# First attention of a four-stage Trainium2 kernel: heads copied in two bf16 parts, probabilities as the stationary operand

## Chip, cores and metric

The kernel runs on all 8 cores of one Trainium2 chip. Each core works alone on 2 of the 16 sequences. The metric is the device time in microseconds of the slowest core.

## What is computed

```python
x = x + xattn0(layernorm(x), ctx, ctx, gamma)     # 8 heads over the 128 positions, tokens = the 256 columns
x = x + ffn0(layernorm(x))                        # 16 experts, top 4
x = x + xattn1(layernorm(x), ctx)                 # fp8-rounded projections, 16 heads
x = x + ffn1(layernorm(x))                        # causal attention, then 8 experts, top 2

def xattn0(q, k, v, gamma):                       # q, k, v: (B, 128, 256)
    qh, kh, vh = (t.reshape(B, 8, 16, 256) for t in (q, k, v))
    qk = einsum('bhdq,bhdl->bhql', qh, kh) / sqrt(16)
    return gamma * einsum('bhql,bhdl->bhdq', softmax(qk), vh).reshape(B, 128, 256)
```

Only the first line is touched by the change. Of each head, 16 of the 128 rows take part in the products, and the softmax runs over 256 columns.

## The kernel before

The program is one block in which each engine has its own list of instructions, joined by semaphores. The stages are, in order: the first attention (`layer0_attention`), the first mixture of experts (`moe` with tag b), the cross attention (tag c, with the context heads x before it), the causal attention (tag d), and the second mixture (tag e). A helper `ticks(steps, stages)` writes each engine's order out: at tick t it calls every stage function f for step t minus its lag. A core has B = 2 batches, a head and batch make one step, so the first attention has 16 steps.

In one step of the first attention (lines of the profile in brackets):

- VectorE makes `qm` from x: normalized, and masked to the 16 rows of the head by `head_mask` (L354).
- TensorE multiplies `qm` with the context `ctxn`, both fp32 and with all 128 rows, into one of 4 PSUM banks S (L430).
- VectorE takes the minimum over the 256 columns (L359); ScalarE exponentiates the two halves with the sums as a by-product (L404).
- VectorE takes the reciprocal of the sums (L366), and GpSimd multiplies the probabilities by it (L314).
- TensorE turns the four 128x128 blocks of the probabilities (L440), ScalarE copies them out of PSUM (L412), and TensorE multiplies them, as the moving operand of 256 columns, with the values of the head (`vT`, made by GpSimd at L308) as a stationary operand of 32 columns (L452).
- After each 4 heads VectorE adds gamma times the result to x (L375). The semaphore `x_ok` that it raises lets the mixture of experts begin.

TensorE's order in a tick is `scores` (lag 0), `turn` (lag 3), `weighted` (lag 4).

The weights of all later stages come as 60 chunks through a ring (`Weights`): `load` requests the upper bf16 part of a chunk, somebody negates it (`negate_on_vector` on VectorE in the first attention, ScalarE later), and `lower` requests a second transfer of the same chunk that is added to the negated part. GpSimd's queue issues all of them (L196 and L219). `BEFORE = 7` chunks are negated and lowered around the first attention. In the mixture b each step of TensorE (`project` at L646 with 24 matmuls, `down` at L683 with 12) uses one chunk, and each step but the `PAUSES` requests one. The tables `LOADS`, `LOWERS` and `NEGATES` say at which step of the later stages a chunk is requested.

`keep_clock` issues matmuls on zeros (L106): 9 at the start of the program, 8 after the first attention. The routing of the mixture b has matmuls of a 128x128 fp32 stationary operand with 16 moving columns (L628), and waits for the normalized x.

Of the kernel before, what the change touches and what calls it, by code (L numbers as in the profile page):

```python
# [17 lines left out]
P = 128  # L18
# [22 lines left out]
class Kernel:  # L41
# [22 lines left out]
    def load_small(self):  # L64
# [7 lines left out]
        self.first_in, self.FIRST, self.SMALL = self.sem("first_in"), 16 * 2, 16 * (len(names) - 2)  # L72
        assert names[:2] == ["head_mask", "gamma"]
# [4 lines left out]
        @self.block.sync  # L78
        def _(sp):
            for b in range(B):  # L80
                sp.dma_start(self.x[:, b, :], io["x"][:, b, :]).then_inc(self.x_in[b], 16)
                if b == 0:
                    for n in names[:2]:
                        sp.dma_start(self.small[n][:], io[n]).then_inc(self.first_in, 16)
                sp.dma_start(self.ctxn[:, b, :], io["ctx"][:, b, :]).then_inc(self.ctx_in[b], 16)
            for n in names[2:]:
# [50 lines left out]
class Weights:  # L137
# [10 lines left out]
    BEFORE = 7  # L148

    PAUSES = (4, 9, 14)  # L150

    LOADS = {
        "c": {**{u: [28 + u] for u in range(8)}, **{u: [27 + u] for u in range(9, 16)}},
# [4 lines left out]
        "c": {**{u: [24 + u] for u in range(12)}, 13: [36], 14: [37], 15: [38]},  # L158
# [4 lines left out]
        "c": {**{u: [25 + u] for u in range(11)}, 11: [36], 12: [37], 13: [38], 14: [39], 15: [40]},  # L163
# [84 lines left out]
def layer0_attention(k: Kernel, w: Weights, scope):  # L248
# [3 lines left out]
    PAIR = 2 * DQ  # L252
    SLOTS = 4
    HALF = P // 2
    STEPS = B * H
    FIRST = [0] + [b * H - 6 for b in range(1, B)]
# [4 lines left out]
    gamma, hmask = k.small["gamma"], k.small["head_mask"]  # L261
    rmask = sb("rmask", [P, H, B])
    qm = sb("qm", [P, SLOTS, D])
    vT = sb("vT", [P, DC, H, PAIR])
    nmax = sb("nmax", [P, SLOTS, DC])
    sums = sb("sums", [P, SLOTS, DC])
    rsum = sb("rsum", [P, SLOTS, DC])
    prob = sb("prob", [P, SLOTS, DC, D])
    probT = sb("probT", [P, 2, DC, D])
    S, PT, R = ps[:, 0:4, :], ps[:, 4:6, :], ps[:, 6:8, :]  # L270
    ctxn, x_in, ctx_in = k.ctxn, k.x_in, k.ctx_in
    (made, moments, pchain, rstd_ok, rmask_ok, q_ok, v_ok, scores_ok, min_ok, exp_ok, recip_ok, prob_ok,
     turned, evac_ok, pv_ok, x_ok) = mine = k.sems(
         "a", "made moments pchain rstd_ok rmask_ok q_ok v_ok scores_ok min_ok exp_ok recip_ok prob_ok turned evac_ok "
         "pv_ok x_ok", k.early)
# [4 lines left out]
    def _(pool):  # L280
        pool.memset(k.half[:], -0.5).then_inc(made, 1)
        pool.memset(ident[:], 0.0).then_inc(made, 1)
        pool.memset(vT[:], 0.0).then_inc(made, 1)
        pool.wait_ge(made, 3)
# [3 lines left out]
        def root(u):  # L288
            if u not in FIRST:
                return  # L290
            b = FIRST.index(u)
# [11 lines left out]

        def value(u):
            h, b = u % H, u // H
            if u >= H:
                pool.wait_ge(pv_ok, u - (H - 1))
            pool.tensor_copy(vT[:, :, h, h % 2 * DQ:(h % 2 + 1) * DQ],  # L308
                             k.ctxT[:, :, b, h * DQ:(h + 1) * DQ]).then_inc(v_ok, 1)

        def scale(u):
            s = u % SLOTS
            pool.wait_ge(recip_ok, u + 1)
            pool.tensor_tensor(prob[:, s], prob[:, s], rsum[:, s, :, None].to_broadcast([P, DC, D]),  # L314
                               ALU.mult).then_inc(prob_ok, 1)

        def load(u):
            if u < 2:
                w.load(pool, 2 + u)

        def fetch(u):
            n = u // 2 - 1
            if u % 2 == 0 and 0 <= n < w.BEFORE - 1:
                w.fetch(pool, n)

        def ctx_lower(u):
            if u == STEPS // 2:
                pool.wait_ge(k.ctx_hi, 1)
                pool.tensor_tensor(k.ctx2[:, 1], k.ctxT[:], k.ctx2[:, 0], ALU.subtract).then_inc(k.ctx_lo, 1)
        later = lambda u: root(u) if u else None  # L330
        ticks(STEPS, [(0, value), (0, later), (2, scale), (0, load), (4, fetch), (2, ctx_lower)])

    @block.vector
    def _(dve):
        def measure(u):

            if u not in FIRST:
                return
            b = FIRST.index(u)
# [5 lines left out]
        def query(u):  # L345
            h, b = u % H, u // H
            if h == 0:
                dve.wait_ge(rstd_ok, b + 1)
                dve.wait_ge(k.first_in, k.FIRST)
                dve.tensor_scalar(rmask[:, :, b], hmask[:], rstd[:, b:b + 1], None, ALU.mult).then_inc(rmask_ok, 1)  # L350
                dve.wait_ge(rmask_ok, b + 1)
            if u >= SLOTS:
                dve.wait_ge(scores_ok, u - (SLOTS - 1))
            dve.tensor_scalar(qm[:, u % SLOTS, :], x[:, b, :], mv[:, b, 0:1], rmask[:, h, b:b + 1],  # L354
                              ALU.subtract, ALU.mult).then_inc(q_ok, 1)

        def minimum(u):
            dve.wait_ge(scores_ok, u + 1)
            dve.tensor_reduce(nmax[:, u % SLOTS, :], S[:, u % SLOTS, :].rearrange("p (c l) -> p c l", c=DC),  # L359
                              AX.X, ALU.min).then_inc(min_ok, 1)  # L360

        def reciprocal(u):
            dve.wait_ge(exp_ok, u + 1)
            if u >= SLOTS:
                dve.wait_ge(prob_ok, u - (SLOTS - 1))
            dve.reciprocal(rsum[:, u % SLOTS, :], sums[:, u % SLOTS, :]).then_inc(recip_ok, 1)  # L366

        def update(u):
            h, b = u % H, u // H
            if h % 4 != 3:  # L370
                return
            dve.wait_ge(pv_ok, u + 1)
            n = h // 4
            rows = slice(n * HALF, (n + 1) * HALF)
            dve.scalar_tensor_tensor(out=x[rows, b, :], in0=R[rows, n, 0:D], scalar=gamma[rows, 0:1],  # L375
                                     in1=x[rows, b, :], op0=ALU.mult, op1=ALU.add).then_inc(x_ok, 1)

        def cross_scales(u):
            if u == STEPS // 2:
                k.cross.make(dve)  # L380

        def negate(u):
            n = u // 2 - 1
            if u % 2 == 0 and 0 <= n < w.BEFORE:
                w.negate_on_vector(dve, n)
            elif u == STEPS - 1:
                w.negate_on_vector(dve, w.BEFORE)
        ticks(STEPS, [(-1, measure), (-1, query), (0, minimum), (1, reciprocal), (1, cross_scales), (3, negate),
                      (5, update)])

    @block.scalar
    def _(act):
        def ctx_upper(u):
            if u == STEPS // 2:
# [3 lines left out]
        def exps(u):  # L398
            s = u % SLOTS
            act.wait_ge(min_ok, u + 1)  # L400
# [1289 lines left out]
```

## Time and profile before

| what | us |
|---|---|
| median of 3 runs | 416.36 |
| all runs | 416.36, 424.25, 399.71 |
| the profiled execution's own time | 402.19 |
| its span, slowest core (core 2) | 400.4 |
| spans of the 8 cores | 396.0 to 400.4 |
| last add to x of the first attention | begins at 50.55, takes 0.50 |
| first projection of the mixture b | begins at 56.31 |

PE is TensorE, PEld its loading of the stationary operand, DVE is VectorE, ACT is ScalarE, POOL is GpSimd and SP is SyncE. Times in the trace are in microseconds from the span's start, and durations marked ns are nanoseconds. A matmul's duration holds its way through the array too, so matmuls overlap: what a row of several takes from start to start is less than the sum of their durations. An fp32 matmul shows as two records, one for each pass. PEclk is the granted TensorE clock as a share of full speed, 1.00 for 2.4 GHz and 0.50 for 1.2 GHz.

### The profile page before, as it was taken

The page shows a single profiled execution, that of the slowest core. Times are in us where ns is not written, and L with a number is a line of the kernel's source. Part 1 is how long each engine was busy: PE and PEld are TensorE (multiplying, and loading weights), DVE is VectorE, ACT ScalarE, POOL GpSimd, SP SyncE. Part 2 cuts the span into 40 slices and gives each one's busy share as a digit, 9 for nine tenths or more (in the row PEclk, how much of TensorE's full clock was granted, in tenths as well). Part 3 has the DMA queues.
Part 4 walks back from the last instruction along what each step waited for, and adds up shares of the span by engine and source line. Part 5 has one row for each costly group of instructions (what it writes and reads, how often), then busy time and mean ns, then how long its engine had stood idle before and what let it go on. Part 6 is the DMA issues. An engine that isn't in the chain of part 4 may idle for free.

```text
span 400.4 us, 7884 instructions; the slowest of 8 cores (396.0 to 400.4 us)
## 1 busy us (share of the span) xinstructions
PE 356.9 (89%) x2696; PEld 279.6 (70%) x2696; DVE 282.9 (71%) x862; ACT 250.3 (63%) x586; POOL 169.5 (42%) x230
## 2 busy tenths in 40 slices
PE   6899989999998758889999987876889879999996
PEld 3665558888884347778888876444666647888885
DVE  3699668899996666799999999563645546354444
ACT  2665537465556868999999984065867736654331
POOL 3878922232413244765665645264345431310000
PEclk8999989999999887999999999899899998999999
DMA  4999999999996889588586671829999957899000
GB/s 89 124 144 147 144 151 139 153 153 153 151 152 90 124 119 144 72 124 111 74 119 102 94 107 16 128 26 136 152 150 145 134 77 106 116 155 124 2 0 29
DMA packets 20952, 44.81 MB, mean 112 GB/s; under 512 B 4384, under 2 KB 5424, under 8 KB 20912
## 3 DMA queue, kind: packets, MB, share of 16 engines
q0 software_dynamic: 17280, 43.00, 76.6%
q1 hardware_dynamic: 3488, 1.05, 1.5%
q8 instruction: 22, 0.36, 0.4%
q10 hardware_dynamic: 144, 0.26, 0.2%
q14 instruction: 18, 0.15, 0.1%
HBM read 87.03 MB, written 0.26 MB: 218 GB/s over the span
## 4 chain that ended last, share of the span: by engine, by line
PE 33%; issue 21%; DVE 19%; POOL 17%; DMA 5%; ACT 3%; SPq 1%; POOLq 0%; DVEq 0%; ACTq 0%
PE ps L646 14%; PE ps L683 5%; POOL ca_rstd L1256 5%; POOL w_upper L196 4%; DVE ca_nq L1515 4%; POOL w_lower L219 4%; DMA w_upper<-in_e_w 3%; DVE ca_stats L1489 3%; PE ps L1323 2%; DVE ca_y L1554 2%; POOL a_prob L314 2%; PE ps L1382 2%; PE ps L452 2%; PE ps L430 2%; PE ps L1347 1%
## 5 line engine op out<-in xcount | busy, mean ns | idle before, releaser
L646 PE MATMUL ps<-m_XT,w_upper 128*128 128x256 bf16 x512 | 88.3, 278 | 0.2 <-DVE m_XT L737 0.2
L210 ACT ACTIVATE w_lower<-w_upper 128x1536 bf16<-128x1536 bf16 (+2 forms) x52 | 70.1, 1352 | 8.7 <-DMA w_upper<-in_e_w 8.7
L646 PE MATMUL ps<-m_XT,w_lower 128*128 128x256 bf16 x256 | 71.1, 278 | 0.0
L646 PEld LDWEIGHTS ps<-m_XT,w_upper 128*128 128x128 bf16 x512 | 50.9, 100 | 7.8 <-DVE m_XT L737 1.0
L683 PE MATMUL ps<-w_upper,m_hT 128*128 128x256 bf16 x256 | 43.6, 273 | 0.8 <-DVE x L832 0.6
L1323 PE MATMUL ps<-w_upper,ct_xs 128*128 128x256 bf16 (+1 forms) x256 | 36.5, 258 | 3.1 <-DVE ct_xs L1103 2.8
L683 PE MATMUL ps<-w_lower,m_hT 128*128 128x256 bf16 x128 | 34.9, 273 | 0.0
L606 ACT ACTIVATE m_hT<-m_hid 128x512 bf16<-128x512 f32 x32 | 20.0, 626 | 23.7 <-DVE m_hid L798 16.7
L1237 POOL TENSOR_TENSOR ca_prob<-ca_prob,ca_rsum 128x512 f32<-128x512 f32 x16 | 16.8, 1049 | 33.6 <-DVE ca_rsum L1547 33.6
L811 DVE TENSOR_TENSOR m_hT<-m_hid,m_hT 128x512 bf16<-128x512 f32 x32 | 22.0, 687 | 12.7 <-ACT m_hT L606 12.7
L219 POOL DMA_DIRECT2D w_lower<-in_e_w x16 | 14.2, 889 | 38.4 <-ACT w_lower L210 35.4
L1323 PE MATMUL ps<-w_lower,ct_xs 128*128 128x256 bf16 (+1 forms) x128 | 30.0, 258 | 0.0
L1446 ACT ACTIVATE ca_qk<-ps,cs_hw 128x256 f32<-128x256 f32 (+1 forms) x64 | 27.8, 538 | 3.0 <-PE ps L1336 3.0
L1323 PEld LDWEIGHTS ps<-w_upper,ct_xs 128*128 128x128 bf16 x256 | 23.9, 102 | 6.9 <-DVE ct_xs L1103 2.1
L683 PEld LDWEIGHTS ps<-w_upper,m_hT 128*128 128x128 bf16 x256 | 24.9, 98 | 4.6 <-DVE m_hT L811 1.6
L646 PEld LDWEIGHTS ps<-m_XT,w_lower 128*128 128x128 bf16 x256 | 25.5, 100 | 3.5
L219 POOL DMA_DIRECT2D w_lower<-in_b_w x16 | 14.2, 890 | 29.6 <-ACT w_lower L210 28.5
L806 DVE TENSOR_TENSOR m_hid<-ps,m_sig 128x512 f32<-128x512 f32 x16 | 11.1, 691 | 22.2 <-ACT m_sig L598 22.2
L1256 POOL TENSOR_TENSOR ca_rstd<-ca_var,half 128x6 f32<-128x6 f32 x16 | 22.0, 1377 | 10.7 <-DVE ca_var L1507 10.7
L1435 ACT ACTIVATE ca_prob<-ps,ca_nmax 128x128 f32<-128x128 f32 x64 | 22.8, 379 | 5.7 <-DVE ca_nmax L1540 5.7
L1264 POOL TENSOR_TENSOR da_nq<-da_ra,da_rb 128x512 f32<-128x512 f32 (+1 forms) x16 | 14.5, 968 | 23.2 <-DVE da_rb L1531 23.2
L598 ACT ACTIVATE m_sig<-ps 128x512 f32<-128x512 f32 x16 | 9.5, 596 | 23.4 <-PE ps L646 23.1
(230 smaller groups left out, 952.2 us busy)
## 6 DMA issues: line engine op xcount, KB each, us to landing
w_upper<-in_b_w POOLq DMA_DIRECT2D x16, 384.0 KB, 11.1
w_lower<-in_b_w POOLq DMA_DIRECT2D x16, 384.0 KB, 11.1
w_upper<-in_e_w POOLq DMA_DIRECT2D x16, 384.0 KB, 11.0
w_lower<-in_e_w POOLq DMA_DIRECT2D x16, 384.0 KB, 11.8
w_upper<-in_c_w POOLq DMA_DIRECT2D x16, 320.0 KB, 8.5
w_lower<-in_c_w POOLq DMA_DIRECT2D x16, 320.0 KB, 7.2
w_upper<-in_d_w POOLq DMA_DIRECT2D x4, 384.0 KB, 8.1
w_lower<-in_d_w POOLq DMA_DIRECT2D x4, 384.0 KB, 7.8
```

The costliest lines, as they stand in the source:

```text
L196: pool.dma_start(self.parts[0][:, s, cols], self.chunks[n]).then_inc(self.upper_in[r], 16)
L210: act.activation(self.parts[1][:, s, cols], self.parts[0][:, s, cols], ACT.Copy, scale=-1.0).then_inc(self.negated, 1)
L219: pool.dma_start(self.parts[1][:, s, cols], self.chunks[n], accum_op=ALU.add).then_inc(self.lower_in[r], 16)
L606: act.activation(hT[:, s, 0].rearrange("p f t -> p (f t)"), hid[:, s, :], ACT.Copy).then_inc(h_hi, 1)
L646: mm = pe.matmul(GU[:, 2 * (u % 2) + half, blocks(f)], w.part(a, FIRST + u, at, at + P), XT[:, b, ch, :], start=(ch == 0 and (a, b) == PRO ...
L683: mm = pe.matmul(OUT[:, e % 2 * B + t, 0:D], hT[:, u % 2, b, f, t * P:(t + 1) * P], w.part(a, FIRST + u, at, at + D), start=(part == 0 and ...
L811: dve.tensor_tensor(hT[:, s, 1].rearrange("p f t -> p (f t)"), hid[:, s, :], hT[:, s, 0].rearrange("p f t -> p (f t)"), ALU.subtract).then ...
L1237: eng.tensor_tensor(prob[:, p], prob[:, p], rsum[:, p, :, None].to_broadcast([P, 4, P]), ALU.mult).then_inc(p_ok, 1)
L1256: pool.tensor_tensor(rstd[:, p, :], var[:, p, :], k.half[:, 0:NH], ALU.pow).then_inc(rstd_ok, 1)
L1323: mm = pe.matmul(QKV[:, bank, lo * P:hi * P], tokens(which, xpart, ch, b), weights, start=(ch == 0 and (wpart, xpart) == PRODUCTS[0]), sto ...
L1435: ins = act.activation(prob[:, p, h, :], S[:, h * P:(h + 1) * P], ACT.Exp, bias=nmax[:, p, h:h + 1], scale=-1.0, accum_out=sums[:, p, h:h ...
L1446: ins = act.activation(qk[:, p, a:b, :].rearrange("p h d -> p (h d)"), TQ[:, a // 4, a % 4 * P:(a % 4 + b - a) * P], ACT.Identity, bias=hw ...
```

## The change

The first attention is written anew. A pair of heads of one batch is spread over the partitions: a selection matrix `pick` (made once from the identity, bf16) picks the 16 rows of each head four times, so that a head takes 64 partitions. Query and context are each split into an upper and a lower bf16 part, and the four copies hold the parts so that one bf16 matmul over 64 rows sums all four products of parts. A step's `scores` are then two bf16 matmuls of 256 columns. The spreading costs four bf16 matmuls of 256 columns per pair (`spread_pair`), and one VectorE copy of 512 columns from PSUM to bf16 (`stacked`).

The probabilities are no longer divided before they are turned. The turned blocks are the stationary operand of `weighted`, and the values, with a column of ones behind the 16 of each head, are 17 moving columns. The sums so come out beside the result, and once per batch VectorE takes the reciprocals and multiplies (`divided`), TensorE turns the result back (`turn_out`) and VectorE adds it to x (`update`). The S banks go from 4 to 3. The lags of TensorE are now 0, 2, 3, and then the spreading of the next pair.

On GpSimd the scaling of the probabilities and the per-step copies of the values are gone; it copies the values once. `head_mask` is no longer an input. The first two chunks are requested once the context of the first batch has landed (before: x and context of both batches), and the second batch's x is asked for after the first batch's context. `BEFORE` goes from 7 to 6, `PAUSES` from (4, 9, 14) to (2, 7, 12), and the tables of stage c move one chunk back in its first steps.

```diff
-        for b in range(B):
-            pool.wait_ge(x_in[b], 16)
-            pool.wait_ge(ctx_in[b], 16)
+        pool.wait_ge(ctx_in[0], 16)
         w.load(pool, 0)
         w.load(pool, 1)
...
+        def spread_pair(j):
+            b, g = j // GROUPS, j % GROUPS
+            if j:
+                pe.wait_ge(stack_ok, j)
+            for kind, ready in ((1, c_lo), (0, x_lo)):
+                pe.wait_ge(ready, b + 1)
+                for part in range(2):
+                    mm = pe.matmul(RS[:, kind * D:(kind + 1) * D], pick[:, kind, part, g * P:(g + 1) * P],
+                                   parts[:, kind, part, b, :], start=(part == 0), stop=(part == 1))
+            mm.then_inc(spread, 1)
...
             for c in range(DC):
-                mm = pe.matmul(S[:, u % SLOTS, c * D:(c + 1) * D], qm[:, u % SLOTS, c * P:(c + 1) * P],
-                               ctxn[:, b, :], start=True, stop=True)
+                mm = pe.matmul(S[:, u % LOGITS, c * D:(c + 1) * D], stack[rows, j % 2, 0, c * P:(c + 1) * P],
+                               stack[rows, j % 2, 1, :], start=True, stop=True)
...
-            for lc in range(DC):
-                mm = pe.matmul(R[rows, h // 4, 0:D], vT[:, lc, h, :], probT[:, u % 2, lc, :],
-                               start=(h % 2 == 0 and lc == 0), stop=(h % 2 == 1 and lc == DC - 1))
+            for qc in range(DC):
+                for lc in range(DC):
+                    mm = pe.matmul(R[:, b, (qc * H + h) * VC:(qc * H + h + 1) * VC],
+                                   probT[:, u % 2, lc, qc * P:(qc + 1) * P], v[:, (lc * B + b) * H + h, :],
+                                   start=(lc == 0), stop=(lc == DC - 1))
...
-        ticks(STEPS, [(0, scores), (3, turn), (4, weighted)])
-    return x_ok, 2 * B
+        spread_pair(0)
+        ticks(STEPS, [(0, scores), (0, others), (2, turn), (3, weighted), (0, pairs)])
+        turn_out(1)
+    return x_ok, B
```

VectorE's new order of a tick is `stacked` (odd steps), `minimum`, one of the others (`measure`, the splitting of the second batch, `k.cross.make`, `divided`, `update`), `negate` (even steps from 4). After the last tick it negates chunk 6, and then divides and updates batch 1.

## Rows read from the trace of the kernel before

**Rows 1.** The page: span, and granted clock in 40 slices.

```profile
span 400.4 us, 7884 instructions; the slowest of 8 cores (396.0 to 400.4 us)
...
PEclk8999989999999887999999999899899998999999
```

**Rows 2.** The chain that ended last, 0 to 140: start, duration, what.

```profile
8.68 1.34 POOL w_upper L196 x2
...
20.10 0.44 PE ps L440 x4
20.54 0.98 PE ps L452 x4
21.52 1.06 PE ps L430 x4
...
50.55 0.50 DVE x L375
...
54.79 1.08 PE ps L628 x8
...
56.31 4.09 PE ps L646 x24
...
60.62 2.62 PE ps L646 x24
```

**Rows 3.** Groups by shape, 0 to 51: count, busy us, mean ns, idle before.

```profile
L314 POOL TENSOR_TENSOR a_prob<-a_prob,a_rsum 128x512 f32<-128x512 f32 x16 | 19.5, 1224 | 4.3 <-DVE a_rsum L366 4.3
...
L404 ACT ACTIVATE a_prob<-ps,a_nmax 128x256 f32<-128x256 f32 x32 | 14.8, 472 | 11.5 <-DVE a_nmax L359 11.5
...
L359 DVE TENSOR_REDUCE a_nmax<-ps 128x2 f32<-128x512 f32 x16 | 11.0, 688 | 6.0 <-PE ps L430 5.9
...
L412 ACT ACTIVATE a_probT<-ps 128x512 f32<-128x512 f32 x16 | 9.6, 597 | 9.9 <-PE ps L440 9.8
...
L201 DVE TENSOR_SCALAR w_lower<-w_upper 128x1536 bf16<-128x1536 bf16 x8 | 5.8, 720 | 0.3 <-DMA w_upper<-in_b_w 0.3
```

**Rows 4.** Instructions in order of time, VectorE, 0 to 10.

```profile
4.42 0.43 DVE L341 BATCH_NORM_STATS2 a_stats<-x 128x6 f32<-128x256 f32 x1 [3.28 <-DMA x<-in_x]
...
8.10 0.69 DVE L359 TENSOR_REDUCE a_nmax<-ps 128x2 f32<-128x512 f32 x1 [1.03 <-PE ps L430]
```

**Rows 5.** Stretches of core 2: length, PE, PEld, DVE, ACT, POOL busy (count), PEclk, DMA.

```profile
5.00:7.50 2.50, 0.60 (x3) 0.58 (x4) 1.03 (x4) 0.00 (x0) 0.80 (x2) 1.00 0.82 142
8.00:11.00 3.00, 3.00 (x8) 2.00 (x7) 2.58 (x7) 1.49 (x6) 2.33 (x6) 0.50 0.54 32
...
52.50:55.50 3.00, 1.99 (x13) 1.41 (x13) 2.10 (x9) 1.50 (x4) 2.47 (x7) 1.00 1.05 160
56.00:59.00 3.00, 2.99 (x14) 1.90 (x14) 2.39 (x16) 1.72 (x3) 0.00 (x0) 0.50 1.03 136
...
148.00:151.00 3.00, 2.50 (x12) 2.14 (x13) 2.29 (x15) 0.92 (x3) 0.90 (x2) 0.50 0.98 141
151.50:154.30 2.80, 2.80 (x21) 2.51 (x19) 2.41 (x10) 1.27 (x4) 1.83 (x3) 0.50 1.07 161
```

**Rows 6.** Instructions in order of time, TensorE of core 1, 13 to 20.

```profile
15.76 1.91 PE L452 MATMUL ps<-a_probT,a_vT 128*32 128x256 f32 x4
...
19.10 1.05 PE L452 MATMUL ps<-a_probT,a_vT 128*32 128x256 f32 x4
```

**Rows 7.** Line L628 of core 4, around 55.3: duration ns minimum/median/maximum.

```profile
L628 PEld LDWEIGHTS ps<-s_b_rw,m_fT x6: 186/190/199, 54.5 to 55.2; 128*128 128x128 f32 x6
...
L628 PEld LDWEIGHTS ps<-s_b_rw,m_fT x2: 305/319/333, 55.3 to 55.5; 128*128 128x128 f32 x2
```

**Rows 8.** Instructions in order of time, GpSimd, 44 to 175.

```profile
93.56 0.87 POOL L219 DMA_DIRECT2D w_lower<-in_b_w  x1 [2.51 <-ACT w_lower L210]
```

**Rows 9.** The tile w_lower, 93.0 to 94.6: time from issue to landing.

```profile
DMA to landing us min/median/max: 12.8/12.8/12.8
```

**Rows 10.** Instructions in order of time, TensorE, 114.5 to 116.

```profile
115.03 0.38 PE L646 MATMUL ps<-m_XT,w_upper 128*128 128x256 bf16 x2
```

More of the change, by code:

```diff
@@ L147 @@
     LEAD = 4
-    BEFORE = 7
-    PAUSES = (4, 9, 14)
+    BEFORE = 6
+    PAUSES = (2, 7, 12)
     LOADS = {
-        "c": {**{u: [28 + u] for u in range(8)}, **{u: [27 + u] for u in range(9, 16)}},
+        "c": {u: [27 + u] for u in range(16)},
         "d": {-1: [43, 44], 0: [45, 46], 1: [47], 2: [48, 49], 3: [50], 4: [51], 5: [52], 6: [53], 7: [54]},
@@ L157 @@
     LOWERS = {
-        "c": {**{u: [24 + u] for u in range(12)}, 13: [36], 14: [37], 15: [38]},
+        "c": {u: [23 + u] for u in range(16)},
         "d": {-1: [39, 40], 0: [41, 42], 1: [43], 2: [44, 45], 3: [46], 4: [47], 5: [48], 6: [49], 7: [50]},
@@ L251, in layer0_attention @@
     DQ = P // H
-    PAIR = 2 * DQ
-    SLOTS = 4
-    HALF = P // 2
+    GROUPS = H // 2
+    COPIES = 4
+    ROWS = COPIES * DQ
+    VC = DQ + 1
     STEPS = B * H
-    FIRST = [0] + [b * H - 6 for b in range(1, B)]
+    PAIRS = STEPS // 2
+    LOGITS, PROBS = 3, 4
+    SCALE = -float(DQ) ** -0.5
     sb = lambda n, s, dt=F32: k.sb(scope, f"a_{n}", s, dt)
@@ L302, in _, with measure @@
         pool.wait_ge(k.ctxT_in, 16)
[L304 to L327, printed above, removed]
+        pool.wait_ge(made, 3)
+        pool.tensor_copy(v[:, :, 0:DQ], k.ctxT[:].rearrange("p c b (h d) -> p (c b h) d", d=DQ)).then_inc(v_ok, 1)
+        root(1)
+        w.load(pool, 2)
+        w.load(pool, 3)
+        for n in range(w.BEFORE - 1):
+            w.fetch(pool, n)
+            if n == 1:
                 pool.wait_ge(k.ctx_hi, 1)
                 pool.tensor_tensor(k.ctx2[:, 1], k.ctxT[:], k.ctx2[:, 0], ALU.subtract).then_inc(k.ctx_lo, 1)
-        later = lambda u: root(u) if u else None
-        ticks(STEPS, [(0, value), (0, later), (2, scale), (0, load), (4, fetch), (2, ctx_lower)])
     @block.vector
     def _(dve):
[L335 to L339, printed above, removed]
+        dve.memset(pick[:], 0.0).then_inc(picked, 1)
+        dve.wait_ge(picked, 1)
+        dve.wait_ge(k.consts, 1)
+        heads = ident[:].rearrange("p (h r) -> p h r", r=DQ)[:, :, None, :].to_broadcast([P, H, 2, DQ])
+        for part in range(2):
+            for kind, at in ((0, slice(part, COPIES, 2)), (1, slice(2 * part, 2 * part + 2))):
+                ins = dve.tensor_copy(pick[:, kind, part].rearrange("p (h s r) -> p h s r", s=COPIES, r=DQ)[:, :, at, :],
+                                      heads)
+        ins.then_inc(pick_ok, 1)
+        def measure(b):
             dve.wait_ge(x_in[b], 16)
@@ L360, in minimum @@
                               AX.X, ALU.min).then_inc(min_ok, 1)
[L362 to L376, printed above, removed]
@@ L380, in cross_scales, with pairs, others @@
+        measure(0)
+        context_lower(0)
+        query_upper(0)
+        query_lower(0)
+        stacked(0)
+        def pairs(u):
+            if u % 2 == 1 and u // 2 + 1 < PAIRS:
+                stacked(u // 2 + 1)
+        def others(u):
+            if u == 0:
+                measure(1)
+            elif u == 2:
+                query_upper(1)
+                query_lower(1)
+            elif u == 3:
+                context_lower(1)
+            elif u == STEPS // 2:
                 k.cross.make(dve)
+            elif u == H + 3:
+                divided(0)
+            elif u == H + 5:
+                update(0)
@@ L382, in negate @@
         def negate(u):
-            n = u // 2 - 1
+            n = u // 2 - 2
             if u % 2 == 0 and 0 <= n < w.BEFORE:
                 w.negate_on_vector(dve, n)
[L386 to L389, printed above, removed]
+        ticks(STEPS, [(0, pairs), (0, minimum), (0, others), (0, negate)])
+        w.negate_on_vector(dve, w.BEFORE)
@@ L391, in _, with context_upper, exps @@
+        divided(1)
+        update(1)
     @block.scalar
     def _(act):
-        def ctx_upper(u):
-            if u == STEPS // 2:
+        def context_upper(b):
+            act.wait_ge(ctx_in[b], 16)
+            act.activation(parts[:, 1, 0, b, :], ctxn[:, b, :], ACT.Copy, scale=SCALE).then_inc(c_hi, 1)
+        def exps(u):
+            s, t = u % LOGITS, u % PROBS
+            act.wait_ge(min_ok, u + 1)
+            if u >= PROBS:
+                act.wait_ge(turned, u - (PROBS - 1))
+            for c in range(DC):
+                ins = act.activation(prob[:, t, c, :], S[:, s, c * D:(c + 1) * D], ACT.Exp,
+                                     bias=nmax[:, s, c:c + 1], scale=-1.0)
+            ins.then_inc(exp_ok, 1)
```

147 lines of the change are left out of this document (83 added, 64 removed).

## Prediction

> **What bounds the kernel now.** I read the page first. The slowest core spans 400.4 us and its TensorE clock is mostly full [rows 1]. The profiled execution took 402.19 us, so 1.8 us lie around the span. It stands 14.2 us under the median of the three runs shown (416.36) and 2.5 us over the lowest (399.71). I make the sum against 402.19, and 2% of that, 8 us, is about what a measurement of this kernel can tell from no change.
>
> Then the chain that ended last. In the first attention it runs through TensorE alone for most steps: four transposes 0.44, four passes with the values 0.98, four passes of scores 1.06, a step of 2.48 us. From the ninth step on GpSimd's scaling of 1.22 us a step and VectorE put it off now and then [rows 2, 3]. The last add to x begins at 50.55 and so ends at 51.05, and the first projection of the mixture begins at 56.31 [rows 2]. From there TensorE has no gap that a weight causes. So a microsecond saved before 51.05 is a microsecond of the whole, as long as the weights keep up.
>
> **Work removed and added, by engine, for one step.** At 2.4 GHz a bf16 matmul of 256 columns takes 0.109 us from start to start: 24 of them take 2.62 us [rows 2].
> - TensorE: the scores fall from 1.06 to 2 x 0.109 = 0.22. Transposes stay 0.44. Spreading adds 4 x 0.109 for two steps, 0.22. The new weighting is four fp32 matmuls, so eight passes, each with a load of 128 stationary columns and only 17 moving ones. The nearest row is the router, eight passes with 16 moving columns in 1.08 us, a semaphore's gap within it [rows 2]. The lower bound is eight transposes at their pace, 0.88. I take 0.95. The sum is 1.83 us, where 2.48 was.
> - VectorE: minimum 0.69, half of a 512-column copy from PSUM at the same price, half of a negation of 0.54 to 0.72: about 1.35 us [rows 3]. The masked query and the reciprocal go.
> - ScalarE: two exponentials of at most 0.47 and a copy of 0.60: 1.54 us [rows 3]. The reads of the sums go.
> - GpSimd: the 1.22 us of scaling and the per-step copies go [rows 3]. What remains are requests, none of which TensorE waits for. The one copy of all values (I bound it by 0.5 and 1.5 us) is done before the first turned block is copied, so I cost it at nothing.
>
> So TensorE would still be the bound, at 1.83 us a step with the clock full.
>
> **The start.** Before, the first minimum begins at 8.10 [rows 4]. Now it waits for the splitting: statistics from 4.42, root, normalize, upper part, lower part, four matmuls of spreading, a copy of 0.69, two of scores. Added up with the durations of like instructions I get 8.7 to 9.7, and the first turn of probabilities at 11 to 12. The making of `pick` (a fill and four copies, 1 to 3 us) lies before x lands at 4.4, under the wait of VectorE that shows there [rows 4].
>
> **The clock.** This decides. From 5 to 11 us TensorE now gets only 8 matmuls of spreading and 4 of scores, 12 x 0.109 = 1.3 us of work at 2.4 GHz in 6 us, because every step of the start waits for VectorE. The trace has such thin stretches. From 5.0 to 7.5 the engine was busy 0.60 of 2.50 us, and the stretch behind it was granted 1.2 GHz. From 52.5 to 55.5, with transposes, two fillers and the router's eight short passes, the bars look busy (1.99 of 3.00), yet 56 to 59 was granted 1.2 GHz [rows 5]. In both, an unbroken run of long matmuls followed and full speed came back (24 projections in 4.09, the next 24 in 2.62 [rows 2]). The contrary is in the rows too: from 148 to 151 the engine, at 1.2 GHz, did six transposes and some projections after a gap, and 151.5 to 154.3 was still at 1.2 GHz [rows 5].
>
> Now take the new steady step at 1.2 GHz. Passes take double: four with the values 1.91 against 1.05 us, the way through the array included [rows 6]. Loads of a stationary operand take 305 to 333 ns where they took 186 to 199 [rows 7]. So scores 0.44, transposes 0.88, spreading 0.44, and weighting 1.3 to 1.9. For the last I take 1.65, nearest to a doubling, since load and pass both slow. That is 3.4 us a step. About half of it is short passes such as the router's, and the longest unbroken run of long ones (spreading, scores, transposes) is 0.88 + 0.44 + 0.88 = 2.2 us before the short ones come again. Before the change, every step was long passes end to end, which brought full speed back from 1.2 GHz within 8 to 11 [rows 5]. The new attention has nothing like it, so I expect a core that enters it at 1.2 GHz to stay there until the projections of the mixture. The cores don't change speed at the same time (core 1 is slow at 15.76, where core 2's steps are at 2.48 us soon after [rows 2, 6]), and the metric is the slowest of eight, so one such core is enough.
>
> The Trainium skill ("TensorE: Matmul & The Clock Gate", LDWEIGHTS) prices a load by its columns at 1.2 per ns, 107 ns for 128, at whatever clock. By that the weighting would stay near 0.9 us at 1.2 GHz. The two loads of [rows 7] speak against it; what it would give is a rival below.
>
> **The sum.** From the first turn at 11.6 TensorE has 16 transposings of 0.88, 16 weightings of 1.65, 13 scores of 0.44, 6 spreadings of 0.88 and two turns back of 0.44: 14.1 + 26.4 + 5.7 + 5.3 + 0.9 = 52.4 us, so 64.0. The tail is the reciprocal and product (0.7) and the last add (0.5), with drains: x is done at 65.5 instead of 51.05, 14.4 later. The fillers, transposes and router ahead of the mixture, also at 1.2 GHz, add 1 us. I take off 2 x 1.5 us for two stretches granted at full speed, each worth the difference between 4.09 and 2.62 [rows 2]; they are likely in the start. The total is +12.5: 402.2 + 12.5 = 414.7, say 415.
>
> **Weights.** GpSimd issued its first two chunks at 8.68 [rows 2], after the second batch had landed; now it is about 6.2, behind the root, so the stream may run 2.5 us ahead. `BEFORE` 6 puts one chunk's lowering, and with the moved pauses up to two, behind a step of the mixture. Chunk 15 was requested at 93.56 and landed 12.8 later, at 106.4 [rows 8, 9]; its projection began at 115.0 [rows 10]. With a later attention that slack of 8.7 us only grows; with an attention 8.7 us earlier it is gone unless the head start holds. VectorE's negations wait for uppers; at a step of 3.4 us all have landed. In stage c the one-chunk shift leaves the first two steps 0.2 us late at worst by the landings; I take 0.2 within the rounding.
>
> **Rivals.**
> - **Full clock (faster).** If the start is dense enough, or the mixture of passes suffices to bring the clock back on every core, the count is 16 x (0.44 + 0.95) + 13 x 0.22 + 6 x 0.44 + 0.44 = 28.2 from 11.3, so 39.5. Stalls behind `k.cross.make` and the second batch's splitting on VectorE add 1 to 3, the tail 1.5: x at 42 to 44, 7 to 9 us earlier, 393 to 395. Up to 2 us of it could be lost to chunk 15 and its like. For it: at 1.83 us a step TensorE has few gaps. Against it: the thin start. Time 394.
> - **Low clock for part of it, or loads that don't slow.** A core that finds full speed after four or five steps loses 1.6 us in each of these (5 x 1.6 = 8, against a gain of 8). With the skill's load price every weighting is 0.75 shorter, 12 us in all. Both give about 402 to 406.
> - **The short passes with 64 rows or the selection cost more than counted**, for instance spreading and copy not hidden: each step 0.3 us longer, 5 us more. It adds to whichever case holds, up to 421.
>
> **Chances.** Low clock through on at least one core, 409 to 421: 0.66. Between, 396 to 409: 0.14. Full clock, 391 to 396: 0.20. Since the second mode is not small, the range reaches from 393 to 421; the likeliest case's own is 409 to 421. Over 2% slower is over 410.2: 0.62. Over 2% faster is under 394.1: 0.14. The rest is 0.24.
>
> **What the changed profile would show.** PEclk near 0.5 from about 8 us until the mixture on the slowest core, the weighting's eight passes at 1.6 to 1.8 us, the chain on TensorE, and the last add to x at 62 to 66. If PEclk is 1.0 in 15 to 40, I am wrong in the clock and the time is 394. If the clock is low but a step is 2.7 us, the loads didn't slow. If the chain runs through VectorE or a DMA, the count by engine is wrong. GpSimd's first requests should stand at about 6.2, and w_lower's landings shouldn't release any projection.

## The result and the profile after

In one series on one chip the changed kernel took 416.95 us in the median of its four runs (416.55 to 434.28) and the kernel before 409.35 in the median of its four (399.71 to 424.25). The ratio is **1.0408, 95% interval 1.0357 to 1.0460**: 4% slower. Here and below the ratios leave out runs in which some cores, mostly those of one die, went on at a lower clock, such as the one of 434.28, and the medians hold them. The profiled execution took 416.72 us, 14.5 more than the 402.19 against which the forecast was summed; that had said 12.5 more, 415. In the four later series the kernel before took 399.7 to 401.0 in the median, so the 416.36 ahead of the prediction was a high reading of it. The forecast time, 415, set beside that 416.36, reads as no change; the sum behind it says 3% slower, against 402.19.

The page of the changed kernel, its span and the granted clock in 40 slices, as in [rows 1]:

```profile
span 414.9 us, 7923 instructions; the slowest of 8 cores (412.6 to 414.9 us)
...
PEclk8555555999999996799999999989899999999999
```

Slices 2 to 7, from 10.4 to 72.6 us, are at 1.2 GHz, and the record has the fall at 7.9. In [rows 1] the clock is back in the second slice. The chain that ended last, core 2 (start, duration, what), beside [rows 2]:

```profile
10.32 0.69 DVE a_nmax L356
...
12.80 1.04 PE ps L476 x4
...
22.28 1.04 PE ps L476 x4
23.33 1.52 PE ps L487 x8
24.85 0.54 PE ps L466 x2
25.38 1.04 PE ps L476 x4
26.43 1.52 PE ps L487 x8
27.95 0.85 PE ps L452 x4
28.80 0.54 PE ps L466 x2
29.34 1.04 PE ps L476 x4
...
63.08 3.24 PE ps L487 x16
...
67.12 0.69 PE ps L495 x2
...
68.03 3.19 PE ps L105 x7
71.22 0.87 PE ps L670 x4
...
74.03 2.79 PE ps L694 x24
```

L476 is the transposing, L487 the weighting, L466 the scores, L452 the spreading, L495 the turning back, L105 the fillers. From 22.28 to 29.34 two steps pass in 7.06 us, 3.53 each, where [rows 2] has 2.48, and TensorE stands in every line up to the last weighting. The first projection of the mixture comes 17.7 us later than the 56.31 of [rows 2].

The last add to x on VectorE and GpSimd's first requests, in the order of time, answering to [rows 2]:

```profile
67.85 0.48 DVE L369 SCALAR_TENSOR_TENSOR x<-ps,s_gamma,x 128x256 f32<-128x256 f32 x1 [0.79 <-PE ps L495]
```

```profile
6.52 1.36 POOL L195 DMA_DIRECT2D w_upper<-in_b_w  x2
```

**Where 14.5 us are.** x is done at 68.33, not 51.05: +17.3. From there to the first projection takes 5.70 instead of 5.26, since the eight fillers at 1.2 GHz run until 71.22, past the first half of the normalization that they should cover, so that all four transposes come behind them (0.87 in the chain, where two took 0.44): +0.4. Then 2.9 come back. The first 24 projections take 2.79, where [rows 2] has 4.09 at 1.2 GHz: -1.3. And in stage e the kernel before had a slow stretch that the changed one has not, -1.6. Its chain there, before and after:

```profile
332.20 9.62 PE ps L646 x72
```

```profile
348.34 8.03 PE ps L694 x72
```

That is 17.3 + 0.4 - 1.3 - 1.6 = 14.8, against 14.5 of the spans.

**All eight cores.** The view by core (span, mean granted clock) has two sorts:

```profile
core 1: 413.8 us, clock 0.970
core 2: 414.9 us, clock 0.896
```

Core 1 looks as if it had been at full speed. It was not: its weighting's loads of the stationary operand in the attention, by shape, take what core 2's take (busy us, mean ns):

```profile
L487 PEld LDWEIGHTS ps<-a_v,a_probT 128*128 128x128 f32 x126 | 28.7, 333 | 0.0
```

All eight cores have 333 ns here, the value that [rows 7] shows at 1.2 GHz. On three of them the recorded clock reads 1.00 from the start on although the engine goes at half pace, so the durations have to be read, not the record alone. The unprofiled runs hint at the control: in one, of 417.17 us, six cores ended at 388.1 to 391.8 and two at 413.0 and 415.4. No trace says which of them had the clock; e3 below has one that did. The metric is the slowest.

### The profile page after: what moved, and what is told of

The parts are those of the page before. It is cut to its first block, busy times and chain, and to the rows that moved or that the text cites. A ratio compares the mean times of both kernels' runs of the same rounds, so it can differ in the third digit from the quotient of the medians.

```text
span 414.9 us, 7923 instructions; the slowest of 8 cores (412.6 to 414.9 us)
## 1 busy us (share of the span) xinstructions
PE 372.0 (90%) x2754; PEld 300.0 (72%) x2764; DVE 275.2 (66%) x850; ACT 248.9 (60%) x557; POOL 149.8 (36%) x199
## 3 DMA queue, kind: packets, MB, share of 16 engines
q1 hardware_dynamic: 3344, 1.04, 1.2%
## 4 chain that ended last, share of the span: by engine, by line
PE 46%; DVE 20%; issue 17%; POOL 10%; DMA 3%; ACT 3%; DVEq 0%; POOLq 0%; ACTq 0%
PE ps L694 14%; PE ps L487 6%; PE ps L731 5%; POOL ca_rstd L1304 5%; DVE ca_nq L1563 4%; PE ps L476 4%; DVE ca_stats L1537 3%; PE ps L1430 3%; PE ps L1371 3%; POOL w_upper L195 3%; DMA w_upper<-in_e_w 2%; POOL w_lower L218 2%; DVE ca_y L1602 2%; PE ps L466 2%; PE ps L1395 2%
## 5 line engine op out<-in xcount | busy, mean ns | idle before, releaser
L694 PE MATMUL ps<-m_XT,w_upper 128*128 128x256 bf16 x512 | 85.5, 273 | 0.3 <-DVE m_XT L785 0.2
L209 ACT ACTIVATE w_lower<-w_upper 128x1536 bf16<-128x1536 bf16 (+2 forms) x53 | 71.3, 1354 | 7.7 <-DMA w_upper<-in_e_w 7.7
L694 PE MATMUL ps<-m_XT,w_lower 128*128 128x256 bf16 x256 | 69.8, 273 | 0.0
L694 PEld LDWEIGHTS ps<-m_XT,w_upper 128*128 128x128 bf16 x512 | 49.9, 98 | 6.8 <-DVE m_XT L785 0.9
L1371 PE MATMUL ps<-w_upper,ct_xs 128*128 128x256 bf16 (+1 forms) x256 | 37.5, 262 | 3.9 <-DVE ct_xs L1151 2.8
L487 PEld LDWEIGHTS ps<-a_v,a_probT 128*128 128x128 f32 x128 | 29.1, 333 | 0.0
L487 PE MATMUL ps<-a_v,a_probT 128*128 128x17 f32 x128 | 27.6, 359 | 0.0
L432 ACT ACTIVATE a_probT<-ps 128x512 f32<-128x512 f32 x16 | 9.6, 597 | 30.0 <-PE ps L476 30.0
L1304 POOL TENSOR_TENSOR ca_rstd<-ca_var,half 128x6 f32<-128x6 f32 x16 | 22.0, 1377 | 10.4 <-DVE ca_var L1555 10.4
```

Source lines behind the costliest of these rows:

```text
L209: act.activation(self.parts[1][:, s, cols], self.parts[0][:, s, cols], ACT.Copy, scale=-1.0).then_inc(self.negated, 1)
L487: mm = pe.matmul(R[:, b, (qc * H + h) * VC:(qc * H + h + 1) * VC], probT[:, u % 2, lc, qc * P:(qc + 1) * P], v[:, (lc * B + b) * H + h, :] ...
L694: mm = pe.matmul(GU[:, 2 * (u % 2) + half, blocks(f)], w.part(a, FIRST + u, at, at + P), XT[:, b, ch, :], start=(ch == 0 and (a, b) == PRO ...
L1304: pool.tensor_tensor(rstd[:, p, :], var[:, p, :], k.half[:, 0:NH], ALU.pow).then_inc(rstd_ok, 1)
L1371: mm = pe.matmul(QKV[:, bank, lo * P:hi * P], tokens(which, xpart, ch, b), weights, start=(ch == 0 and (wpart, xpart) == PRODUCTS[0]), sto ...
```

## The experiments

All are timed beside the kernel before on the same chip. Two of them do not compute the reference: e6 leaves out the lower halves of the probabilities and values in the weighting, and e9 gives each head the scores of both heads of its pair, added up.

| kernel | median us | ratio to before, 95% |
|---|---|---|
| changed kernel | 416.95 | 1.0408 (1.0357 to 1.0460) |
| e1 fillers in the start | 410.67 | 1.0245 (1.0169 to 1.0322) |
| e2 weighting with 120 columns | 397.77 | 0.9921 (0.9895 to 0.9946) |
| e4 both | 396.85 | 0.9882 (0.9846 to 0.9919) |
| e8 both, again | 396.54 | 0.9899 (0.9864 to 0.9933) |
| e5 both, late requests | 397.01 | 0.9929 (0.9894 to 0.9963) |
| e7 changed, late requests | 416.78 | 1.0403 (1.0345 to 1.0460) |
| e10 before, early requests | 399.08 | 0.9986 (0.9962 to 1.0009) |
| e6 weighting in bf16 | 393.03 | 0.9795 (0.9726 to 0.9863) |
| e9 scores over 128 rows, on e4 | 393.08 | 0.9826 (0.9787 to 0.9865) |
| e11 e4, constants later | 395.92 | 0.9898 (0.9866 to 0.9930) |
| e12 e1, constants later | 393.73 | 0.9844 (0.9817 to 0.9871) |

The theory was the forecast's: TensorE enters the attention at 1.2 GHz and stays there, and without that the change is a gain. The rivals: the passes, loads and the longer start cost the time at any clock; or the earlier requests of the weights matter.

**e1, the start filled.**

```diff
-        k.keep_clock(pe, 9)
+        k.keep_clock(pe, 22)
...
+        def fill(u):
+            if u < 2:
+                k.keep_clock(pe, 3)
         spread_pair(0)
-        ticks(STEPS, [(0, scores), (0, others), (2, turn), (3, weighted), (0, pairs)])
+        k.keep_clock(pe, 3)
+        ticks(STEPS, [(0, scores), (0, others), (2, turn), (3, weighted), (0, pairs), (0, fill)])
```

> The changed kernel with 22 filler matmuls ahead of the first spreading instead of 9, 3 behind it and 3 more in each of the first two steps, all before the first turn of probabilities, so they stand where TensorE waits anyway. Nothing else is changed. Theory A (the low clock through the attention, entered in the thin start, is the loss): every core keeps the full clock from the start, a step takes 1.8 to 2.1 us on TensorE, eight passes of weighting take 0.9 to 1.1 us, x is done at 42 to 45, and the time is 388 to 392, as the cores at full speed in the runs after the change had it. Rival B (the count of short passes, the selection and the longer start cost the time, whatever the clock): 414 to 417 as before the fillers. Rival C (the start is filled but the thin steps lose the clock by themselves later): full speed until some step and then half, 395 to 410.

The spans by core (span, clock) of the profiled run, which took 408.36:

```profile
core 0: 400.3 us, clock 0.940
core 1: 390.4 us, clock 0.965
...
core 5: 406.6 us, clock 0.929
```

Six cores have 389.5 to 391.5, as theory A says, and two haven't, as rival C says. On core 2 a pair of steps at full speed in the chain:

```profile
16.61 0.45 PE ps L452 x4
17.06 0.32 PE ps L466 x2
17.38 0.59 PE ps L476 x4
17.96 0.80 PE ps L487 x8
18.77 0.32 PE ps L466 x2
19.09 0.59 PE ps L476 x4
19.67 0.80 PE ps L487 x8
```

These last 3.87 us, 1.93 a step, with the same instructions that take 7.06 after the change. So the count of passes isn't the loss, and rival B falls. Cores 0 and 5 fell to 1.2 GHz at 28, five others at 38 to 39, in the last steps of the attention, and core 7 not in the attention. Core 5 in three stretches (length, PE busy, PEclk, DMA share, GB/s), and what VectorE did in the middle one:

```profile
11.00:26.00 15.00, 15.00 (x119) 1.00 1.04 159
26.00:32.00 6.00, 0.96 (x10) 0.66 0.88 136
32.00:38.00 6.00, 5.92 (x28) 0.50 0.74 96
```

```profile
30.16 0.20 DVE L1083 RECIPROCAL cs_inv<-s_c_in_scale 128x8 f32<-128x8 f32 x1 [6.01 <-DMA s_b_db<-in_b_db]
```

VectorE waited 6.01 us in `k.cross.make` for the last of the small inputs, with the copy of the next stack queued behind it; TensorE ran dry, and the attention went on at 1.2 GHz. On core 0 VectorE waited 1.28 us for the same input, TensorE stood for only 0.40 of it, and that core fell too. e12 tests whether this is the cause. The kernel's 410.67 is still slower than the kernel before, with a ratio of 1.0245.

**e2, longer passes in the weighting.**

```diff
-                    mm = pe.matmul(R[:, b, (qc * H + h) * VC:(qc * H + h + 1) * VC], probT[...],
-                                   v[:, (lc * B + b) * H + h, :], ...)
+                    mm = pe.matmul(R[:, b, at:at + 120], probT[...], vw[:, src:src + 120], ...)
```

with `at` and `src` where the 17 columns began, the results ordered by head, and `divided` in two instructions for it.

> The changed kernel with each weighting matmul streaming 120 moving columns instead of 17; the 103 further ones give sums that later matmuls overwrite or nobody reads. The start, the stationary loads and all waits are as they were, and each pass of weighting is longer, so TensorE has more work. Theory A (the short passes keep the clock from coming back): cores that enter the attention at half speed get full speed back soon after the steady steps begin, and the time falls to 391 to 398 in spite of the added work. Rival B (loads and the count of passes cost the time, the clock is a side effect): 416 or more, and 2 to 5 more where the eight passes become longer. Rival C (the start decides and nothing later can bring it back): half speed until the mixture, 416 to 420.

Its four runs lie within 397.64 to 398.00. The chain (L480 is the transposing, L492 the weighting, L470 the scores):

```profile
14.47 1.04 PE ps L480 x4
15.51 1.69 PE ps L492 x8
...
17.59 0.59 PE ps L480 x4
18.19 0.89 PE ps L492 x8
```

The start is as thin as after the change and the first steps are at half pace; between 16 and 18 full speed comes, by the durations on every core, and it stays until the attention ends. x is done at 46.8 at the latest. Seven times the moving columns in 128 passes make the kernel 19 us faster than the changed one. Rivals B and C fall: the loss is the clock, and since in these first steps nothing but the length of the passes differs from the changed kernel, its thin weighting is what kept the clock from coming back there.

**e4 and e8, both edits.**

> Both edits together: fillers in the start and 120 moving columns in the weighting. Theory A: the clock is full on every core already by the fillers, so the wider passes can only cost: eight passes of 120 columns at full speed instead of 17, where the load of the stationary operand already takes the longer part. 388 to 394, at most 3 us above the kernel with the fillers alone. Rival (the wide passes help by something else than the clock, as fewer stalls between load and pass): faster than the fillers alone by over 1 us.

> The kernel with the fillers in the start and 120 moving columns, once more, as the partner on the same chip for the late requests: 395 to 397.

396.85 and 396.54. x is done by 45.6 on every core of e4's profile, 5.5 before the kernel before, with a step of 2.02 (0.32 scores, 0.59 transposing, 0.89 weighting, half of 0.44 spreading). e4 missed its range of 388 to 394, and it is 14 us under the fillers alone, since e1 didn't keep the clock on every core. The profiled run of e8, which took 402.98, shows what the wide passes do for a core that loses it. On core 1 the small input for which core 5 of e1 waited came late, and TensorE stood for 9.28 us:

```profile
36.59 0.60 PE L470 MATMUL ps<-a_stack 64*128 64x256 bf16 x2 [9.28 <-DVE a_stack L354]
```

It began again at 1.2 GHz, with a weighting of 1.69, and two steps later the weighting was back at 0.89. The two cores of e1 that fell at 28 had no such return before x was done, at 55.0 and 61.5.

**e3, e7, e5 and e10, the requests of the first weight chunks.** e3 and e7 are the changed kernel, and e5 is e4, with the waits as they were before the change:

```diff
-        pool.wait_ge(ctx_in[0], 16)
+        for b in range(B):
+            pool.wait_ge(x_in[b], 16)
+            pool.wait_ge(ctx_in[b], 16)
```

(e10 goes the other way, on the kernel before, waiting for x and the context of the first batch.) No run undoes `BEFORE`, `PAUSES` or the tables.

> The changed kernel with the second part undone: the first two weight chunks are requested once both batches of x and of the context have landed, as before the change. Theory A (TensorE at half speed sets the end of the attention and no weight is late): 415 to 418, no difference from the changed kernel, with first requests at about 8 us instead of 6.5. Rival (the early requests take DMA share from the inputs or GpSimd's time from the first normalization, so the start is later by them): 0.5 to 2 us faster.

Its six runs lay between 415.81 and 455.47, too far apart for a ratio, so the same edit was timed once more as e7. The profile, of the run of 415.81, shows something about the changed kernel's attention all the same. Core 5 entered it at 1.2 GHz (length, PE busy, PEclk, DMA share, GB/s):

```profile
8.00:11.00 3.00, 2.54 (x10) 0.50 0.45 20
11.00:15.00 4.00, 4.00 (x22) 0.59 0.87 133
15.00:20.00 5.00, 5.00 (x43) 1.00 0.99 154
```

Full speed came at 14.3, just ahead of the first weighting; TensorE had been at transposes, spreading and scores without a gap since 10.6. Core 7 got it back at 15.0 in the same way, held it to 42 and ended at 387.2, while core 6, with the same instructions 0.05 us earlier than core 7, stayed at 1.2 GHz. So a core that enters at 1.2 GHz can still get away in the start. What decides it is open.

> The changed kernel with the first two chunks requested as before the change, once more, since five of the six runs of it were disturbed on one die. Theory A: 415 to 418, no difference from the changed kernel. Rival (early requests delay the inputs or the first normalization): 0.5 to 2 us faster.

416.78 against 416.95 for the changed kernel. With the clock full the mixture begins earlier, and the weights are pressed harder:

> Fillers in the start and 120 moving columns in the weighting, as in the run that had both, and the first two weight chunks requested as before the change, once both batches have landed. With the clock full the attention ends at 45.6 and the weights have less slack, so this is where the second part of the change can show. Theory A (no weight sets the pace even now: chunk 15 landed at 104.9 and the mixture's projections ran on without a gap): within 1 us of the kernel with both edits, 395 to 398. Rival (the head start of the early requests is used up by the earlier mixture, so a late chunk stops TensorE in the mixture): 1 to 3 us slower, 398 to 400, and a landing of a weight releases a projection.

397.01 against 396.54 for e8 on the same chip: ratios 0.9929 and 0.9899, with intervals that overlap.

> The kernel before with only the second part of the change: the first two weight chunks are requested once the first batch has landed. Theory A (no weight sets TensorE's pace in the first attention or the mixture, whose chunk 15 has 8.7 us of slack): 399 to 402, no difference from the kernel before. Rival (weights ahead of time move the whole chain of lowerings): 1 to 3 us faster.

0.9986, with 1 inside the interval. In all three settings the earlier requests move nothing that can be measured.

**e6, half the passes in the weighting, in bf16.**

```diff
-    v = sb("v", [P, DC * B * H, VC])
-    probT = sb("probT", [P, 2, DC, D])
+    v = sb("v", [P, DC * B * H, VC], BF16)
+    probT = sb("probT", [P, 2, DC, D], BF16)
```

> The changed kernel with the turned probabilities and the values held in bf16, so the weighting is four passes and four loads a step where it was eight; this leaves out the lower halves of both in the weighting. Start, waits and clock fillers as after the change. Theory A (at half speed each of the eight passes costs its load, 0.19 us, and TensorE sets the step): a step goes from 3.53 to about 2.77, x is done 12 us earlier at about 56, and the slowest core is at 403 to 406 if it stays at half speed; where the passes taken out make the rest dense enough for the full clock, 389 to 397. Rival (the step at half speed isn't TensorE's: the chain of scores, minimum, exponentials and copy has its own length near 3.5): 414 to 417.

393.03, with 0.9795 (0.9726 to 0.9863). The rival falls, and so does my size. Core 5's chain, still at 1.2 GHz:

```profile
16.42 1.04 PE ps L476 x4
17.46 0.09 PE ps L487 x4
```

Four bf16 passes move the chain by 0.09 us, where I expected 0.76 and eight fp32 passes take 1.52. In the loads by source, this weighting's take 104 to 151 ns before 17.9 and 95 to 98 after 18.3; the fp32 ones 333 at 1.2 GHz and 192 at 2.4. Half the passes at their old price would have saved 0.76 of the 1.52, and 1.43 went: most of it is the type. The Trainium skill ("TensorE: Matmul & The Clock Gate", Weight-path perf modes) says that a fast load is used for 128 weights of a type other than fp32; the trace agrees in direction. With this step the clock also came back, on every core between 18 and 25. Then another bound appears, on VectorE at the end of the attention:

```profile
38.16 0.56 DVE L200 TENSOR_SCALAR w_lower<-w_upper 128x1536 bf16<-128x1536 bf16 x1 [3.88 <-DMA w_upper<-in_b_w]
```

The negation of a weight chunk, queued ahead of `divided`, waits 3.88 us for its landing. So an attention this fast is held by its weights.

**e9, scores over 128 rows.**

```diff
-                mm = pe.matmul(..., stack[rows, j % 2, 0, c * P:(c + 1) * P], stack[rows, j % 2, 1, :], ...)
+                mm = pe.matmul(..., stack[:, j % 2, 0, c * P:(c + 1) * P], stack[:, j % 2, 1, :], ...)
```

> Fillers in the start and 120 moving columns, with each score matmul over all 128 rows of the stack instead of the 64 of its head; so the scores of the two heads of a pair are added up and each head gets the sum, which changes what is computed. Count, columns, waits and loads are the same. At full speed the two 64-row score passes take 0.32 us to the next instruction and the four transposes behind them 0.59, where four transposes behind a weighting take 0.44. Theory A (the load of an operand with another number of rows isn't laid beside the pass before it, so each change from 64 to 128 rows and back costs about 0.1): 0.22 and 0.44 in their place, a step of about 1.8 us instead of 2.01, x done 3 to 4 us earlier, and 391 to 394 in all. Rival (the added time is that of the bf16 to fp32 change, or of the wait for the exponentials): step 2.0, 395 to 398.

393.08, and the chain:

```profile
24.84 0.22 PE ps L470 x2
25.05 0.44 PE ps L480 x4
25.49 0.89 PE ps L492 x8
```

0.66 us where the 64-row scores and their transposing took 0.91. The step falls from 2.02 to 1.77, and x is done at 42.7 instead of 45.6. So each change between 64 and 128 rows costs 0.1 to 0.15 at 2.4 GHz. What it is shows in the loads of the changed kernel, at 1.2 GHz (PEld, the idle time before in brackets):

```profile
24.78 0.13 PEld L466 LDWEIGHTS ps<-a_stack 64*128 64x128 bf16 x2
25.31 0.50 PEld L476 LDWEIGHTS ps<-ident,a_prob 128*128 128x128 f32 x3 [0.41 <-issue]
```

The load stands idle for 0.41 us until the pass before it is nearly through. At 2.4 GHz the load ahead of the transposing stands idle in e4 and not in e9:

```profile
24.47 0.42 PEld L480 LDWEIGHTS ps<-ident,a_prob 128*128 128x128 f32 x4 [0.21 <-issue]
```

```profile
24.78 0.47 PEld L480 LDWEIGHTS ps<-ident,a_prob 128*128 128x128 f32 x4
```

The Trainium skill ("TensorE: Matmul & The Clock Gate", Part 3: Packing small matmuls, The mechanism) says that a load overlaps running matmuls only where the row group differs. Here the same 128 rows overlapped and the change of rows did not; the measurement decides.

**e11 and e12, the constants of the cross attention later.**

```diff
-            elif u == STEPS // 2:
+            elif u == STEPS - 2:
                 k.cross.make(dve)
```

> Fillers and 120 moving columns, and VectorE's making of the cross constants (k.cross.make) put into step 14 of the attention instead of step 8. It waits for the small inputs, the last of which lands 4 to 22 us after its issue at 12.6, so between 17 and 35, and step 8 comes at 24 to 27. Theory A (on the core where that input is late, VectorE stands and TensorE with it, and the slowest of eight cores is often this one): no core waits for it, 394 to 396, 1 to 2 us under the kernel without the move (396.5 and 396.9). Rival (the slowest core is set by stretches at 1.2 GHz in the later stages, whatever happens here): no difference, 396 to 397.

> The kernel with the fillers in the start and 17 moving columns, and the same move of k.cross.make to step 14. With step 8, two of eight cores fell to half speed at 28, one of them while TensorE waited 4.4 us for VectorE behind that input; the six others fell at 38 to 40, at the end of the attention, and the time was 408 to 413. Theory A (it is the stall that costs these cores the clock, and the steps alone hold it until 38): every core reaches 38 at full speed and the time is 391 to 394. Rival (steps with 17 columns lose the clock by themselves in the middle of the attention on some core): 400 to 412 again, with a core at half speed before 35.

e11 is at 395.92, 0.6 under e8, with ratios of 0.9898 and 0.9899: with wide passes the move changes nothing that the ratio can tell, though the stalled core of e8's 402.98 has no like among e11's four runs (394.19 to 396.56). e12 takes 393.73 where e1 took 410.67, from this one line. Its core 2, in stretches as above:

```profile
11.00:26.00 15.00, 15.00 (x121) 1.00 1.04 155
26.00:35.00 9.00, 9.00 (x75) 1.00 1.05 157
35.00:38.00 3.00, 3.00 (x27) 1.00 1.06 156
```

The rows of the other seven look the same up to 38. On cores 2 and 3 the clock then fell, at 39.2 and 38.8, without a gap in TensorE's work. The scores had run out at 36.5 to 36.7, and only transposing and weighting were left. Core 2, the slowest of the eight at 394.1:

```profile
39.00:40.00 1.00, 1.00 (x8) 0.60 1.09 175
```

Core 4 had the old stall once more: the small input landed 26.4 us after its issue, at 39.65, VectorE waited 3.06 us for it even in step 14, and x was done at 48.8. So full steps with 17 columns, scores and spreading among them, held full speed for the 27 us from 11 to 38 on eight of eight cores, and the last steps, without these, didn't on two. Once begun at 1.2 GHz they didn't bring it back: not on the eight cores of the changed kernel's profile, nor on the two of e1 that fell at 28, nor on core 5 of e3, which fell behind the same late input. e12 computes all of the reference and beats both kernels: 1.6% under the kernel before, with an interval of 1.3 to 1.8%.

## Why the prediction was right in its mechanism and off in its terms

**The clock: right for this run, too strong as a rule.** It was low from 8 us (said: about 8) to the mixture on every core of the profile, through an attention that is TensorE's alone. e2 and e12 show it from the other side: the same attention with the clock kept, or with longer passes that bring it back, takes 393.0 to 398.0. But a core that enters at 1.2 GHz need not stay there, as cores 5 and 7 of e3 show. The reading of [rows 5] behind the step, that full speed came back "within 8 to 11", was wrong too: that row has 0.50 for all of 8 to 11, and the clock rose at 11.2.

**The start: 1.2 short.** The first minimum began at 10.32, not 8.7 to 9.7, and the first turn at 12.80, not 11.6. The statistics began at 4.73 instead of 4.42, and spreading and the first scores took 0.62 each at 1.2 GHz. The start was counted with matmuls of 0.109, though the forecast held that it wasn't at full speed. With the clock full (e1, core 2) the first turn stands at 12.04, so the clock is about 0.8 of the 1.2, as an estimate.

**The step: 3.53, said 3.4.** Weighting 1.52 (said 1.65); scores 0.54 (0.44), transposing 1.04 (0.88), because of the change of rows that e9 isolates; spreading 0.85 (0.88). From the first turn to the last weighting it is 66.32 - 12.80 = 53.5, against 52.0 without the second turn back, which the sum holds and which ran in the tail. By term, over the attention: the transposings came to 16.2 (said 14.1) and the scores to 7.0 (5.7), the weightings to 24.5 (26.4). "The short passes with 64 rows cost more than counted" was a rival of 5 us; it is real, at 0.25 a step, and smaller.

**The tail and what follows: 2.0 and 0.4, said 1.9, with that turn back, and 1.** x was done at 68.33, not 65.5.

**The two stretches at full speed, -3: the size held, the place didn't.** There was none in the attention. 2.9 came back in the mixture and in stage e. That the sum missed by only 2 us (12.5 against 14.5) is in part luck: 2.8 too little up to x, 0.6 too much behind it, and a gain of the right size from two places that it hadn't named.

**The step that failed** is the sum up to the last add: +14.4, where 17.3 was measured. Its mis-sized terms are the start (1.2 short) and, in the step, the transposings (2.1 short) and the scores (1.3 short), priced without the wait that each change between 64 and 128 rows brings; the weighting, 1.9 too dear, hid part of it. The 3 us taken off for two stretches at full speed, likely in the start, had nothing behind them there. On the whole the number stands 2 us low.

**The full-clock case: said 394, and 1.83 a step.** The step is 1.93: the weighting is 0.80 (said 0.95), and the change of rows adds 0.25. x is done at 43.1 to 45.5 on seven cores of e12 and at 48.8 on the eighth (said 42 to 44), and the kernel takes 393.73. With the changed kernel's attention, the one profiled core that held the clock (e3, core 7) ended at 387.2. The stall behind `k.cross.make` that I named at 1 to 3 us was there; what it does to the clock I didn't see.

**The price of a load.** By the Trainium skill's one price for 128 columns ("TensorE: Matmul & The Clock Gate", LDWEIGHTS) the weighting would have stayed near 0.9 at 1.2 GHz. The trace has 333 ns for a load and 1.52 for the eight; [rows 7] had it right.

**Weights.** First requests at 6.52 (said 6.2). In the mixture no landing of a weight releases a matmul on the slowest core, in either direction (e5, e7, e10). What the forecast missed is that in a faster attention the uppers' landings are late for VectorE (e6).

## What to carry to other kernels

Where a change makes TensorE's work lighter, cost it at both clock levels and ask which one it can keep and which one it can reach again: this step kept 2.4 GHz from 11 to 38 us, and once it ran at 1.2 GHz it didn't get back. A few fillers where the engine waits anyway, and no foreign wait in the queue of the engine that feeds it, turned 4% slower into 1.6% faster. And price a thin matmul by the type of its operands first: seven times the columns added 0.09 us to eight fp32 passes at 2.4 GHz.

## What the runs showed that was not expected

- The recorded clock can read 1.00 from the start on a core that works at half pace (three of eight cores of the changed kernel, loads of 333 ns and a mean of 0.970 to 0.983). Durations tell.
- An fp32 load of 128 columns takes 186 to 199 ns at 2.4 GHz and 333 at 1.2; eight weighting passes take 0.80 with 17 columns and 0.89 with 120 at 2.4 GHz, 1.52 and 1.69 at 1.2. Four in bf16 move the chain by 0.09 at either clock.
- A change between 64-row and 128-row operands keeps the next load from being laid beside the pass before it: 0.1 to 0.15 us each at 2.4 GHz.
- After a stall, steps with 120 moving columns brought full speed back within two steps (e8, core 1); steps with 17 didn't in 27 us (e1, core 0).
- One small input of 16 KB landed 3.5 to 26.4 us after its issue, from core to core and run to run. The core where it is late can be the one that sets the time: in e1 it spans 406.6 us, where six others span 389.5 to 391.5.
